# Stacked query and key terms: built on chip with 0/1 matrices instead of through DRAM

**Trace summary.** How to read it: one execution, slowest core, us unless ns; L and a number is a source line. 1 busy time by engine, 2 the same in 40 slices (tenths; PEclk the granted TensorE clock), 3 DMA queues, 4 the chain that set the end, 5 groups by cost and what they waited for, 6 DMA issues and landing times.

```text
span 291.2 us, 5975 instructions; the slowest of 8 cores (282.0 to 291.2 us)
## 1 busy us (share of the span) xinstructions
PE 238.4 (82%) x1944; PEld 178.4 (61%) x1944; DVE 216.7 (74%) x562; ACT 145.0 (50%) x511; POOL 107.8 (37%) x155
## 2 busy tenths in 40 slices
PE   0579999998888486675887875999998997999994
PEld 0467677676766265352346443777676676888883
DVE  1376676999698998936644655877699899888896
ACT  2045798596479164636766553423766242122120
POOL 3048989998988867881032010000000110000000
PEclk9979999999999999975568597899999999999999
DMA  6999836422326555896694276403740000100001
GB/s 93 238 255 304 237 68 152 100 47 75 72 74 162 147 126 145 222 272 147 172 225 120 84 184 175 138 0 115 191 131 3 1 2 0 38 0 3 2 0 36
DMA packets 42781, 33.19 MB, mean 114 GB/s; under 512 B 2432, under 2 KB 41600, under 8 KB 42624
## 3 DMA queue, kind: packets, MB, share of 16 engines
q1 hardware_dynamic: 42320, 32.74, 43.9%
q10 hardware_dynamic: 432, 0.08, 0.1%
HBM read 21.28 MB, written 11.53 MB: 113 GB/s over the span
## 4 chain that ended last, share of the span: by engine, by line
PE 38%; DVE 22%; DMA 16%; issue 8%; POOL 8%; ACT 4%; SPq 2%; DVEq 0%; ACTq 0%
PE bank L880 13%; PE bank L901 11%; DMA rel_scratch<-rel_rows 7%; DMA rel_shifted<-rel_scratch 5%; PE bank L719 4%; DVE t L1241 3%; DMA ctxT<-in_ctxT 3%; DVE q_own L1228 2%; PE bank L806 2%; DVE probsT L1170 2%; ACT probs L963 2%; PE bank L788 2%; DVE rel_shifted L1152 2%; POOL vals_lo L669 2%; POOL keys_lo L669 2%
## 5 line engine op out<-in xcount | busy, mean ns | idle before, releaser
L1241 DVE SCALAR_TENSOR_TENSOR t<-bank,gate,t 128x256 f32<-128x256 f32 x124 | 52.9, 476 | 6.2 <-PE bank L901 6.1
L901 PE MATMUL bank<-vals_hi,q_own 128*128 128x256 f16 x256 | 49.6, 277 | 2.5 <-DVE q_own L1228 2.0
L1015 ACT ACTIVATE q_own<-bank 128x512 f16<-128x512 f32 x32 | 19.1, 596 | 56.6 <-PE bank L901 37.2
L639 POOL TENSOR_TENSOR var<-mean_var,eps 128x1 f32<-128x1 f32 x28 | 7.4, 263 | 104.2 <-DVE mean_var L1060 103.8
L963 ACT ACTIVATE probs<-bank,neg_max 128x128 f32<-128x128 f32 x96 | 33.8, 367 | 15.6 <-DVE neg_max L1164 12.9
L901 PE MATMUL bank<-vals_lo,q_own 128*128 128x256 f16 x128 | 35.5, 277 | 0.0
L963 ACT ACTIVATE probs<-rel_shifted,neg_max 128x128 f32<-128x128 f32 x64 | 24.8, 391 | 12.6 <-DVE neg_max L1159 12.4
L806 PE MATMUL bank<-shape_constants,probs 128*128 128x128 f32 x160 | 28.3, 305 | 3.3 <-ACT probs L963 2.9
L901 PEld LDWEIGHTS bank<-vals_hi,q_own 128*128 128x128 f16 x256 | 25.5, 100 | 8.0 <-DVE q_own L1228 2.6
L954 ACT ACTIVATE rel_rows<-bank 128x512 f32<-128x512 f32 x32 | 19.0, 593 | 19.1 <-PE bank L772 14.0
L880 PE MATMUL bank<-x2T_hi,keys_hi 128*128 128x256 f16 x128 | 24.9, 277 | 2.9 <-DVE q_own L1228 2.8
(11 more groups left out here) (136 smaller groups left out, 513.9 us busy)
## 6 DMA issues: line engine op xcount, KB each, us to landing
rel_scratch<-rel_rows SPq DMA_DIRECT2D x16, 512.0 KB, 4.8
rel_shifted<-rel_scratch SPq DMA_DIRECT2D x16, 256.0 KB, 4.9
keys_staged<-in_keys SPq DMA_DIRECT2D x24, 128.0 KB, 3.1
vals_staged<-in_values SPq DMA_DIRECT2D x12, 256.0 KB, 4.2
qk_stack<-qk_scratch SPq DMA_DIRECT2D x4, 512.0 KB, 6.0
cross_weights<-in_cross_weights SPq DMA_DIRECT2D x2, 512.0 KB, 10.3
ragged_weights<-in_ragged_weights SPq DMA_DIRECT2D x1, 1024.0 KB, 15.7
relative_weights<-in_relative_weights SPq DMA_DIRECT2D x2, 512.0 KB, 7.8
```

Source lines behind the costliest of these rows:

```text
L901: ins = nc.tensor.matmul(banks[bank][:, t * D:(t + 1) * D], hT[q % 2][hp][:, j * width + t * P:j * width + (t + 1) * P], vals[vp][:, e, :] ...
L1015: nc.scalar.activation(hT[q % 2][0][:], banks[hidden_bank(q)], ACT.Relu).then_inc(h_hi, 1)
L1241: nc.vector.scalar_tensor_tensor(acc[:, b], part, own, acc[:, b], ALU.mult, ALU.add).then_inc(y_added, 1)
```

**Timings so far.**

- time, 3 runs: 291.87 to 294.51 us, median 293.39 us
- profiled execution: 293.01 us; span of its slowest core (core 2) 291.2 us
- spans of the other cores: 282.0 to 288.5 us
- busy in the span: PE 82%, DVE 74%, ACT 50%, POOL 37%
- DMA: 33.19 MB, 43.9% of the engines' time on SP's queue
- largest DMA groups: rel_rows stores 16 x 512 KB, rel_shifted loads 16 x 256 KB, stack loads 4 x 512 KB, parts stores 4 x 256 KB and 8 x 128 KB

**Reference program.**

```
x = x + tanh(g_xattn[0]) * cross_attention(layernorm(x), ctx)        # 16 heads of 16
x = x + tanh(g_ffn[0])   * ragged_attention(layernorm(x))            # 8 heads, widths 256/128/64/32 by token quarter
x = x + tanh(g_xattn[1]) * layernorm(x) * decayed_sum(ctx * ctx)     # r = 0.9 r + ctx*ctx along the tokens
x = x + tanh(g_ffn[1])   * relative_attention_and_experts(layernorm(x))
```

```
ac      = einsum('bihd,bjhd->bhij', q, k)
bd_full = einsum('bihd,phd->bhip', q, p)          # p: projected positions, 255 of them
bd      = bd_full[:, :, i, i - j + (S - 1)]       # each row shifted by its own index
att     = softmax((ac + bd) * scale)
```

**Modification.** Five things change.

1. `store_parts`, `load_stack` and `qk_scratch` go. PE picks the rows of a stack with 0/1 matrices: `pick_terms`, four per batch (two for q, two for k), each of four matmuls that read `qk_parts` and write 512 columns of bank 3 or 4 (`pick_bank`); ScalarE copies each into `qk_stack` (`pick_copy`). The first two fill q, the last two k. `rel_products` of a batch needs the first (its first half unit) or the second copy, `scores` all four.
2. The 0/1 matrices lie where ctxT was; POOL clears them once cross attention is through (`clear_picks`), ScalarE sets the ones in eight activations (`set_picks`).
3. There are four row buffers instead of two; the two new ones lie in the cross layer's weights. A buffer is written again when the store of the same unit of the batch before has landed.
4. The rows of `rel_scratch` lie as token, head, position instead of head, token, position: what a partition stores is one run of 4 x 256 values instead of four runs of 256. The loads still read runs of 128 values.
5. The planner knows the new operations, has other durations for row transfers and weight stages, new values of `HASTE`, `PATIENCE` and `IDLE`, and a `STAGE_HASTE` of its own for each kind of operation, so the order on all engines is another.

```
+PICKS = 4
+RELS = 4
+def pick_bank(n, i):
+    return 4 if i % 2 and n < LATE else 3
-HASTE = [-5000, 0, 0, -2000, -5000, 0, 5000, 2000, 5000, 0, 0, 0]
+HASTE = [-6000, 0, 2000, 1000, -6000, 0, 6000, -6000, 3000, 1000, 2000, 4000]
-STAGE_HASTE = dict.fromkeys(WEIGHTS, -60000) | dict.fromkeys(("square", "decayed", "decayed_copy"), 60000)
+STAGE_HASTE = dict(added=-1000, choose=-42000, constants=-43000, copy_v=-47000, decayed=54000, decayed_copy=63000, expert_T=18000, expert_copy=40000, expert_low=9000,
+                   fetch=14000, heads=6000, hid_high=-35000, high=-7000, input_copy=1000, inverse_T=3000, inverse_copy=6000, inverses=6000, logits=-16000, low=-16000,
+                   max=1000, norm=2000, out=-1000, pick=27000, pick_copy=-35000, place=5000, pos_high=26000, pos_load=32000, pos_low=19000, pos_store=83000,
+                   positions=28000, rel=1000, rel_copy=1000, rel_load=8000, rel_store=18000, router_exp=54000, rstd=67000, scale=-59000, scale_queries=49000,
+                   scale_wq=-85000, select=-2000, shift=-20000, source=-99000, split_high=-67000, split_low=-59000, square=119000, stage=-64000, tanh=-30000,
+                   transpose=3000, unselect=11000, update=-1000, v=-9000, zero=-38000)
-PATIENCE, IDLE = 500, 10
+PATIENCE, IDLE = 100, 43
...
-            add("sp", "store", n, 0, 1950, [("low", n, 0), ("load", step(RELATIVE, b - 2), 0)], moves=1460, last=360)
-            add("sp", "load", n, 0, 500, [("store", n, 0), ("scores", step(RELATIVE, b - STACKS), 3)], moves=1460)
+            for i in range(PICKS):
+                add("pe", "pick", n, i, 440, [("low", n, 0), ("select", 0, 0)], takes=pick_bank(n, i))
+                add("act", "pick_copy", n, i, 520, [("pick", n, i), ("scores", old, 3), ("rel", old, 7)], frees=pick_bank(n, i))
...
-                add("sp", "rel_store", n, u, 450, [("rel_copy", n, 2 * u + 1)], moves=1460)
-                add("sp", "rel_load", n, u, 450, [("rel_store", n, u), ("exp", *four)], moves=730)
+                add("sp", "rel_store", n, u, 450, [("rel_copy", n, 2 * u + 1)], moves=1650)
+                add("sp", "rel_load", n, u, 450, [("rel_store", n, u), ("exp", *four)], moves=1000)
...
-        add("sp", "stage", c, 0, 1400, free, moves=1700, last=360)
+        add("sp", "stage", c, 0, 1400, free, moves=2200, last=500)
...
+        rel_old = weights[CROSS][:].rearrange("p w k d -> p (w k d)").rearrange("p (u h r) -> p u h r", u=2, h=4)
+        relrow = [rel_new[:, 0], rel_new[:, 1], rel_old[:, 0], rel_old[:, 1]]
+        picks = ctxT[:].rearrange("p b k s -> p (b k s)").bitcast(F16).rearrange("p (i part r c) -> p i part r c", i=2, part=2, r=GROUPS)
...
-        rel_scratch = nc.dram_tensor("rel_scratch", (B, 4, 4, S, RELP), F32, kind="Internal")
+        rel_scratch = nc.dram_tensor("rel_scratch", (B, 4, S, 4, RELP), F32, kind="Internal")
...
+                def clear_picks():
+                    pool.wait_ge(qk_done, step(CROSS, B - 1) + 1)
+                    pool.wait_ge(v_done, step(CROSS, B - 1) + 1)
+                    nc.gpsimd.memset(picks[:], 0.0).then_inc(picks_zeroed, 1)
...
+                def pick_terms(n, i):
+                    b = batch(n)
+                    if b == 0 and i == 0:
+                        pe.wait_ge(picks_set, 4)
+                    pe.wait_ge(qk_split, b + 1)
+                    take(pick_bank(n, i), "stack")
+                    for j in range(2):
+                        for part in range(2):
+                            ins = nc.tensor.matmul(banks[pick_bank(n, i)][:, j * KT * S:(j + 1) * KT * S], picks[:, i // 2, part, 2 * (i % 2) + j, :], parts[:, b % 2, i // 2, part],
+                                                   start=(part == 0), stop=(part == 1))
+                    ins.then_inc(picked, 1)
...
+                def pick_copy(n, i):
+                    b = batch(n)
+                    if b >= STACKS:
+                        act.wait_ge(scores_done, unit_index(step(RELATIVE, b - STACKS) + 1, 0))
+                        act.wait_ge(rel_done, 8 * (b - STACKS + 1))
+                    act.wait_ge(picked, PICKS * b + i + 1)
+                    nc.scalar.activation(stack[:, b % STACKS, i // 2, 2 * (i % 2):2 * (i % 2) + 2], banks[pick_bank(n, i)].rearrange("p (r k s) -> p r k s", r=2, k=KT), ACT.Copy).then_inc(stack_filled, 1)
...
                 def rel_copy(n, h):
...
-                    if u >= 2:
-                        act.wait_ge(rel_stored[u - 2], 16 * (b + 1))
-                    else:
-                        wait(act, rel_stored[u + 2], 16 * b)
+                    if b:
+                        act.wait_ge(rel_stored[u], 16 * b)
+                    elif u >= 2:
+                        act.wait_ge(o_done, step(CROSS, B - 1) + 1)
```

More of the change, by code:

```diff
@@ L236, in timetable @@
                 j = 4 * b + u
-                two, four = ((step(RELATIVE, (j - i) // 4), (j - i) % 4) for i in (2, 4))
+                four = step(RELATIVE, (j - 4) // 4), (j - 4) % 4
                 for h in (2 * u, 2 * u + 1):
                     half = (n, h - 1) if h else (step(RELATIVE, b - 1), 7)
-                    add("pe", "rel", n, h, 320, [("load", n, 0), ("pos_load", 0, 0), ("rel_copy", *half), ("exp", *unit(FIRST_STACK - 1))])
-                    add("act", "rel_copy", n, h, 480, [("rel", n, h), ("rel_store", *two)])
-                add("sp", "rel_store", n, u, 450, [("rel_copy", n, 2 * u + 1)], moves=1460)
-                add("sp", "rel_load", n, u, 450, [("rel_store", n, u), ("exp", *four)], moves=730)
+                    add("pe", "rel", n, h, 320, [("pick_copy", n, min(h, 1)), ("pos_load", 0, 0), ("rel_copy", *half), ("exp", *unit(FIRST_STACK - 1))])
+                    add("act", "rel_copy", n, h, 480, [("rel", n, h), ("rel_store", *four), ("out", step(CROSS, B - 1), 0)])
+                add("sp", "rel_store", n, u, 450, [("rel_copy", n, 2 * u + 1)], moves=1650)
+                add("sp", "rel_load", n, u, 450, [("rel_store", n, u), ("exp", *four)], moves=1000)
             user = last_scores(k)
-            add("pe", "scores", n, u, 540 if rel else 650, ([("load", n, 0)] if rel else [("place", n, 0)]) + ([("exp" if DIRECT[user] else "shift", *unit(user))] if user >= 0 else [])
+            add("pe", "scores", n, u, 540 if rel else 650, ([("pick_copy", n, PICKS - 1)] if rel else [("place", n, 0)]) + ([("exp" if DIRECT[user] else "shift", *unit(user))] if user >= 0 else [])
                 + ([("copy_pT", *unit(k - 1))] if not DIRECT[k] and k and DIRECT[k - 1] else []))
@@ L694, in _ @@
             def _(pe):
[L696 removed]
+                read = dict(qk=qk_split, placed=placed, decayed=decayed_copied, positions=pos_split, stack=stack_filled, v=v_copied, x=xT_copied, inverses=inv_T_copied, out=x_updated, experts=x2T_copied, logits=exp_done)
                 filled, last_turn = dict.fromkeys(read, 0), {3: {}, 4: {}}
@@ L944, in high_parts, with set_picks @@
                     ins.then_inc(qk_hi, 1)
+                def set_picks():
+                    act.wait_ge(picks_zeroed, 1)
+                    act.wait_ge(ident_loaded, 16)
+                    one = m["ident"].rearrange("p (r h d) -> p r h d", r=GROUPS, h=2)
+                    for i in range(2):
+                        for part in range(2):
+                            own_terms = picks[:, i, part].rearrange("p r (h d a c) -> p r h a c d", h=2, a=2, c=2)
+                            for other in range(2):
+                                ins = nc.scalar.activation(own_terms[:, :, :, other, part] if i else own_terms[:, :, :, part, other], one, ACT.Copy)
+                            ins.then_inc(picks_set, 1)
+                def pick_copy(n, i):
[5 more added lines that the diff above has]
+                    nc.scalar.activation(stack[:, b % STACKS, i // 2, 2 * (i % 2):2 * (i % 2) + 2], banks[pick_bank(n, i)].rearrange("p (r k s) -> p r k s", r=2, k=KT), ACT.Copy).then_inc(stack_filled, 1)
                 def rel_copy(n, h):
```

52 lines of the change are left out of this document (18 added, 34 removed).

**Forecast.** A chain of waits was taken to bound the 60 us before the experts, PE work the last 104 us. T0 156.2 + 118.3 = 274.5 us, plus 1.8 us, gave 276 us; own range 270 to 283, 8-in-10 range 264 to 289 us.

**After the run.** The edit saved 6.5% of the run time.

The changed kernel takes 273.9 us (median of 4 runs, 273.17 to 275.6), the kernel before 293.95 us (4 runs, 291.87 to 296.44): a ratio of 0.9348, with an interval of 0.9272 to 0.9424. The forecast was 276 us. In some executions, whatever the kernel, the cores of one half of the chip, or of both, run at a lower granted clock; all times and ratios here are medians and ratios of the executions without that. The profiled execution took 275.6 us; its slowest core is core 4 with a span of 273.8 us, the other cores lie between 266.5 and 273.6 us.

A forecast was written before the change was run, and what follows sets the result against it.

The forecast's parts named there:

- T0: Start of the first expert matmul, at 173.78 us before; forecast at 156.2 us, 17.6 us earlier.
- The round trip of batch 0: Low parts to first relative product: 9.2 us through DRAM become 1.5 us with a pick; batch 0 gains 7.7 us.
- Batch 1 and the row buffers: Batch 1's row copies: store wait gone, first at 121 us (119 to 126), 1.6 us apart, last ends at 132.8 us.
- The store and the load: DMA pair behind batch 1's last row copy: keeps its 10.8 us, ending at 143.6 us; bounds 5.4 to 17.6 us.
- From there to T0: Batch 1's last shift to first expert matmul: small steps of 14.6 us, less 2 us of clock loss, so 12.6 us.
- sign of being wrong: Mark against the forecast: T0 near 170 us with SP's stage waits between row stores, or row copies waiting for bank 6.
- From T0 to the end: Experts and later batches: 107.5 us of PE work, 4.0 us of holes, 6.8 us at the end, 118.3 us together.
- The order: Order of steps on all engines: changes, can't be read from a row; at best the VectorE and PE hole shrinks.
- What else was costed at nothing: Clearing and setting 0/1 matrices (5 us if uncovered), row layout, removed DMA issues, new waits: taken as free.
- the slower case through SP's stages: Rival, chance 0.08, 298 us: three weight stages ahead of batch 1's row stores in SP's queue cost 23 us.
- The middle case, 287 us: Rival, chance 0.20: only direct waits go, ScalarE and bank 6 take the chain; T0 gains 9 us, picks take 3.
- Nothing moves: Rival, chance 0.08, 293 us: another bound takes the place, such as batch 1's norms on a nearly full VectorE.

The follow-up runs named there:

- b_bufs: Kernel before with four row buffers alone, its order kept: 293.79 us beside 293.13 us, ratio 1.0003.
- a_2bufs: Changed kernel, order kept, with two row buffers as before: 273.99 us, ratio 0.9271 to the kernel before.
- b_search: Kernel before, structure whole, with planner weights searched for it and the change's durations of row transfers and weight stages: 279.16 us, ratio 0.9466.
- b_picks: Kernel before with picks set as blocks into its old list in place of the DRAM trip, two buffers, old row layout: 314.02 us, ratio 1.0687.
- b_all: Kernel before with all of the change but its new order (picks as blocks, four buffers, new row layout): 314.09 us, ratio 1.0677.
- a_oldw: Changed kernel replanned with the planner weights HASTE, STAGE_HASTE, PATIENCE and IDLE of before: 297.1 us, ratio 1.0113 to the kernel before.
- a_lay: Changed kernel, order kept, with rows in DRAM as head, token, position again: 274.99 us, ratio 0.9323 to the kernel before.

**Why the prediction came out as it did.**

The time was right, 276 us against 273.9 us, and the rest of what made it was so in part only: T0 and the stretch behind it missed by about ten us each, in opposite directions, and most of the gain was put down to the wrong cause. Batch by batch, the kernel after on its slowest core:

| step | predicted | measured |
|---|---|---|
| low parts of batch 0 ready | 105.6 | 107.5 |
| first relative product behind them | 1.5 later | 2.7 later |
| low parts of batch 1 ready | 117.3 | 119.3 |
| last row copy of batch 0 | some 118 | 122.6 |
| first row copy of batch 1 | 121 | 124.8 |
| last one of batch 1 ends | 132.8 | 139.2 |
| last shift of batch 1 | 143.6 | 148.5 |
| T0 | 156.2 | 166.5 |
| T0 to the end of the span | 118.3 | 107.3 |

The rows for it, from the timelines of PE, ScalarE and VectorE (start, duration, and in brackets the wait ahead):

```profile
107.63 0.60 PE L763 MATMUL bank<-qk_parts,ctxT 128*128 128x256 f16 x4 [1.10 <-DVE qk_parts L1183]
110.14 0.39 PE L790 MATMUL bank<-pos_stack,qk_stack 64*128 64x256 f16 x2
118.60 0.72 DVE L1183 TENSOR_TENSOR qk_parts<-bank,qk_parts 128x256 f16<-128x256 f32 x2
122.61 0.65 ACT L992 ACTIVATE cross_weights<-bank 128x512 f32<-128x512 f32 x1
124.81 0.57 ACT L992 ACTIVATE rel_rows<-bank 128x512 f32<-128x512 f32 x1
138.56 0.60 ACT L992 ACTIVATE cross_weights<-bank 128x512 f32<-128x512 f32 x1
148.49 0.68 DVE L1190 TENSOR_TENSOR rel_shifted<-bank,rel_shifted 128x512 f32<-128x512 f32 x1
130.87 2.02 PE L724 MATMUL bank<-xnT,relative_weights 128*128 128x128 f32 x16 [0.33 <-ACT xnT L952]
151.13 3.75 PE L724 MATMUL bank<-xnT,relative_weights 128*128 128x128 f32 x16 [0.28 <-ACT xnT L952]
166.45 0.38 PE L898 MATMUL bank<-x2T_hi,keys_hi 128*128 128x256 f16 x2
```

**The round trip of batch 0**: right in kind. The 9.2 us became 2.7 us. The forecast of 1.5 us left out that the first product stands in PE's list behind the second and third pick: a row of PE at 109.17 us holds eight matmuls of picks. Its own mark of under 2.5 us was missed by this. A pick of four matmuls spans 0.60 us there, not the 0.44 us taken.

**Batch 1 and the row buffers**: the start of 121 us was 3.8 us short, of which 2 us because its low parts came later than before, not at the same time. More of it comes from batch 0: its last row copy ran at 122.6 us, not at some 118 us, since its last two products stand behind picks of batch 1 in PE's list. The row copies of batch 1 came every 1.96 us, not 1.6 us; the last ended 6.4 us behind the forecast. ScalarE is 27.3 of 30 us busy from 120 to 150 us. It was the thing that is late next, as the step said; but between the first and the last of these copies ScalarE also makes five weight splits, the high parts of batch 2 and two of its pick copies of 0.6 us, and the rate had none of these. The wait on a store is gone, as told; that it was worth anything is not borne out by b_bufs or a_2bufs.

**The store and the load** behind them: from 139.2 to 148.5 us are 9.3 us, against 10.8 us taken from the earlier trace rows. The page of the Trainium skill that the prediction used (DMA: Bandwidth & Descriptors, section Anatomy of one DMA — SWDGE (gpsimd) path) fits its formula to DMAs that GpSimd issues, while these come from SP's queue; its estimate was 5.8 us for the pair, and the trace does not agree. The landings of both kinds, to be read beside the earlier trace rows, are

```profile
DMA to landing us min/median/max: 2.7/4.0/5.6
```

where the least is still 2.7 us, the median fell from 4.8 to 4.0 us and the most from 8.8 to 5.6 us, while the engines are 61% busy from 120 to 150 us and not 82%.

**From there to T0**: 18.0 us instead of 12.6 us. This is the term that failed. It was taken as a chain of small steps that stays; but in the new order PE has batch 3's f32 projection, 3.75 us, and pieces of batches 2 and 3 between the steps of batch 1. What looked like a latency was a place in a list. The 2 us of clock loss that the step took back did not come back either: from 145 to 154 us the clock was 0.50, and the same projection that took batch 2 2.02 us took batch 3 3.75 us. With the terms before, T0 is 10.3 us late on the forecast, 7.3 us ahead of before and not 17.6 us. It lies nearer to the prediction's own sign of being wrong, 170 us, than to 156 us.

**From T0 to the end**: 107.3 us instead of 118.3 us. The sum was 107.5 us of PE work, 4.0 us of holes and 6.8 us at the end; measured from the real T0 are 98.2, 2.3 and 6.9 us. The holes at the end and the end itself were nearly right, and the work was 9.3 us less. But the sum was made for a T0 of 156.2 us, and from there to the real T0 PE did not stand still:

```profile
156.20:166.45 10.25, 8.22 (x62) 4.88 (x61) 5.93 (x17) 8.51 (x23) 0.89 (x2) 1.00 0.44 164
```

Cut at 156.2 us, the same sum holds term by term: 8.2 + 98.2 = 106.4 us of work against 107.5, 2.0 + 2.3 = 4.3 us of holes against 4.0, and 6.9 us at the end against 6.8. So the size of the work was right, and wrong was what stood in it: the pieces of batches 2 and 3, the picks of both among them (the last copy of a pick starts at 163.6 us), come ahead of the experts and not behind their start. That is why the two misses are of one size. A late T0 costs only what PE idles meanwhile, here 2.0 of 10.25 us. The prediction had no reason for this, and the half of the stretch from 150 to 180 us that it put behind 156.2 us was a guess; that it came out was luck.

**The order** was written down as what can't be read from a row and costed at nothing. It was the largest term. b_search puts 15 us on an order that fits and some 3 to 4 us on the structure, where the prediction had the whole 17 us as direct gain from the trip. With picks set into the old list (b_picks, b_all), or in a list planned with the old weights (a_oldw), the structure is worth a loss.

**What else was costed at nothing** did not show: SP's issues still wait for POOL's staging buffers, longer than in the earlier trace rows, as this row of the waits of its queue shows, but the last such stage is issued at 111.23 us, ahead of the first row store at 112.67 us.

```profile
SPq L583 <- POOL vals_lo L668: 54.2, 11, 9.8
```

**The rivals**: the slower case through SP's stages had its waits and they fell on nothing. The middle case, 287 us, had the mechanism that showed (ScalarE takes the chain over, T0 gains 9 us by the rival and gained 7.3 us), and missed the gain behind T0. "Nothing moves" was mis-weighed: without the new order it is what comes, or worse. Of the marks, four held (no trip, no row copy that waits on a store, clock of 0.91 from 120 to 150 us, PE 97.7% busy behind T0), and three failed (batch 0's first product under 2.5 us, which took 2.7 us; T0; and some 110 us of PE work behind it, which were 98).

**What to carry to other kernels.**

A kernel whose engines run fixed lists has its order as a part of every change: try a change of structure with an order made anew for it, and the old structure with an order made anew as well, or the gain is put down to the wrong one. Here each structure lost 20 to 32 us in the other's list, and some 15 of the 20 us won were to be had without touching the data path. When such a kernel is forecast, cut the time at the point where the bound changes and ask of the work of later batches on which side of it the order puts it; a late start of the last stage and a small rest behind it are the same microseconds counted twice.

**What the runs showed of the hardware.**

**VectorE beside POOL.** Tensor_scalar instructions of one line and shape, 128x256 f32, took 0.41 us or 1.12 to 1.24 us in one kernel:

```profile
105.75 0.41 DVE L1106 TENSOR_SCALAR aux_all<-x_all,mean_var,rstd 128x256 f32<-128x256 f32 x1
110.11 1.24 DVE L1106 TENSOR_SCALAR xn<-aux_all,mean_var,rstd 128x256 f32<-128x256 f32 x1
116.88 1.12 DVE L1106 TENSOR_SCALAR aux_all<-x_all,mean_var,rstd 128x256 f32<-128x256 f32 x1 [1.14 <-POOL rstd L640]
```

and POOL in that time:

```profile
103.65 1.04 POOL L661 TENSOR_TENSOR ctx_squares<-ctx_squares,val_scale 128x512 f32<-128x512 f32 x1
106.92 0.19 POOL L638 TENSOR_TENSOR var<-mean_var,eps 128x1 f32<-128x1 f32 x1 [2.23 <-DVE mean_var L1098]
108.70 1.33 POOL L668 TENSOR_TENSOR keys_lo<-ctx_squares,keys_hi 128x512 f16<-128x512 f32 x1
110.00 1.20 POOL L668 TENSOR_TENSOR vals_lo<-ctx_squares,vals_hi 128x512 f16<-128x512 f32 x1
116.81 1.04 POOL L661 TENSOR_TENSOR keys_staged<-keys_staged,key_scale 128x512 f32<-128x512 f32 x1
```

POOL idled between 104.69 and 106.92 us, around the short one, and had a split or a scaling under way when each of the long ones began; both end 0.15 us behind it, at 111.35 and 118.00 us. The Trainium skill (SBUF — State Buffer, section Terms) says that VectorE and GpSimd arbitrate for one port pair and that the loser blocks for the whole instruction; the trace agrees with this for these instructions, as VectorE ends just behind POOL each time. The norms of the relative layer stand on the chain of batch 1, and POOL's weight splits, which nobody needs before T0, add 0.7 to 0.8 us to some of their steps; the statistics between them keep 0.42 us, also at 115.10 us beside a split. No run here moved the splits away.

**Run lengths in DRAM.** Stores with runs of 256 values (a_lay) landed in 2.9, 3.7 and 5.3 us (least, median, most, loads included) and with runs four times as long in 2.7, 4.0 and 5.6 us; a_2bufs, with the long runs, has 2.6, 3.0 and 5.1 us, so the difference between the layouts is no larger than that between kernels of one layout.

**The clock.** Behind T0, from 166.45 to 266.9 us, PE was busy 93.7 to 98.2 of 100.45 us on the eight cores, and the granted clock was 1.00 on all of them, the level of 2.4 GHz. The low level shows ahead of T0:

```profile
140.00:145.00 5.00, 3.07 (x26) 1.47 (x25) 3.64 (x11) 3.77 (x15) 0.89 (x2) 0.98 0.58 184
145.00:154.00 9.00, 8.60 (x44) 6.29 (x44) 5.88 (x20) 6.75 (x25) 0.00 (x0) 0.50 0.32 107
```

PE was busy 3.07 of 5.00 us before it fell, and 8.60 of 9.00 us before it rose. In b_search the clock was 0.66 from 150 to 180 us, against 0.92 in the kernel after, at nearly the same busy time.
